# Criss-cross attention on eight cores: row tiles split eight ahead into the place of the row sums, four of them wholly on GpSimd

**Profiler page.** One profiled execution on the slowest core, in us unless ns is written; L12 is line 12 of the kernel. 1 busy time (PEld: TensorE's weight loads), 2 busy tenths in 40 slices (PEclk: granted clock), 3 DMA queues, 4 the chain that ended last, 5 costly groups with the idle time before them and its releaser, 6 DMA issues.

```text
span 543.2 us, 11916 instructions; the slowest of 8 cores (537.7 to 543.2 us)
## 1 busy us (share of the span) xinstructions
PE 403.3 (74%) x3984; PEld 247.7 (46%) x3984; DVE 405.4 (75%) x561; ACT 329.4 (61%) x631; POOL 208.9 (38%) x179
## 2 busy tenths in 40 slices
PE   0000000089999997998776769999999999999997
PEld 0000000073345542766675745555555555555553
DVE  0099978964457676688989889887877787797773
ACT  0000000003469999776677689888888888888882
POOL 0000000007064553418989984444434444453330
PEclk9999999999999999899999999999999999999999
DMA  7899999837998813601776858788788887888762
GB/s 216 307 335 340 344 339 340 271 106 230 330 343 305 282 62 75 237 2 40 234 231 217 230 173 220 245 233 238 226 233 233 233 235 233 231 238 231 232 203 86
DMA packets 33514, 124.11 MB, mean 228 GB/s; under 512 B 3760, under 2 KB 4528, under 8 KB 27184
## 3 DMA queue, kind: packets, MB, share of 16 engines
q1 hardware_dynamic: 31824, 121.65, 71.7%
q10 hardware_dynamic: 1632, 1.70, 1.2%
HBM read 106.56 MB, written 16.78 MB: 227 GB/s over the span
## 4 chain that ended last, share of the span: by engine, by line
PE 59%; DMA 14%; DVE 13%; ACT 6%; issue 5%; POOL 2%; ACTq 0%; DVEq 0%; POOLq 0%; SPq 0%
PE banks L647 20%; PE banks L492 10%; PE banks L651 10%; DVE region L872 8%; DMA tail<-x_chan_dram 6%; DMA scal<-bqk_dram 4%; PE banks L506 4%; DMA feed<-x_rows_dram 4%; PE banks L607 3%; PE banks L611 3%; PE banks L609 3%; ACT tail L747 3%; PE banks L467 2%; DVE parts L978 2%; POOL parts L429 1%
## 5 line engine op out<-in xcount | busy, mean ns | idle before, releaser
L429 POOL TENSOR_SCALAR parts<-feed,scal 128x1024 f16<-128x1024 f32 (+1 forms) x61 | 76.5, 1255 | 81.5 <-DMA feed<-x_cols_dram 77.6
L978 DVE SCALAR_TENSOR_TENSOR parts<-feed,scal,parts 128x1024 f16<-128x1024 f32 x61 | 93.0, 1529 | 7.4 <-POOL parts L429 6.8
L647 PE MATMUL banks<-wv_high,work 128*128 128x512 f16 x256 | 97.1, 379 | 0.4 <-ACT work L798 0.4
L647 PE MATMUL banks<-wv_low,work 128*128 128x512 f16 x256 | 97.0, 379 | 0.0
L607 PE MATMUL banks<-work,parts 128*128 128x64 f16 (+1 forms) x512 | 63.8, 201 | 16.3 <-DVE work L1048 6.5
L790 ACT ACTIVATE banks<-feed 64x512 f32<-64x512 f32 x128 | 75.4, 589 | 0.8
L473 PE MATMUL banks<-small,group_f 128*128 128x4 f32 x2 | 0.6, 352 | 94.7 <-DVE small L853 94.7
L780 ACT ACTIVATE banks<-region 128x512 f32<-128x512 f32 x64 | 68.3, 1068 | 1.7
L1066 DVE SCALAR_TENSOR_TENSOR resb<-banks,bias_out 128x512 f32<-128x512 f32 x64 | 44.1, 690 | 31.6 <-PE banks L651 30.7
L651 PE MATMUL banks<-wv_high,work 128*128 128x512 f16 x256 | 65.7, 379 | 0.0
L611 PE MATMUL banks<-work,parts 128*128 128x64 f16 (+1 forms) x512 | 63.8, 201 | 0.0
(11 more groups left out here) (149 smaller groups left out, 937.6 us busy)
## 6 DMA issues: line engine op xcount, KB each, us to landing
feed<-x_cols_dram SPq DMA_DIRECT2D x64, 512.0 KB, 5.3
region<-x_chan_dram SPq DMA_DIRECT2D x29, 1024.0 KB, 25.0
tail<-x_chan_dram SPq DMA_DIRECT2D x20, 1024.0 KB, 16.7
out_dram<-resb SPq DMA_DIRECT2D x64, 256.0 KB, 5.5
feed<-x_rows_dram SPq DMA_DIRECT2D x28, 512.0 KB, 4.6
region<-x_chan_dram SPq DMA_DIRECT2D x12, 256.0 KB, 17.7
region<-x_rows_dram SPq DMA_DIRECT2D x4, 512.0 KB, 8.0
resb<-wv_dram ACTq DMA_DIRECT2D x1, 1024.0 KB, 5.5
```

Of the source, the lines that this page charges most:

```text
L429: nc.gpsimd.tensor_scalar(x_high(f)[:, rows], tile_at(f)[:, rows], alpha, 1.0, ALU.mult, ALU.mult).then_inc(x_high_pool, 1)
L647: pe.matmul(out_bank[n % 3], y_high[n % 2][:, k * P:(k + 1) * P], right[:, k], start=False, stop=False, skip_group_check=True)
L978: nc.vector.scalar_tensor_tensor(out=low_parts_of, in0=x, scalar=alpha, in1=high, op0=ALU.mult, op1=ALU.subtract).then_inc(x_ready, 1)
```

**Old kernel.**

| what | value |
|---|---|
| measured time, 3 runs | 546.5, 562.05, 562.76 us |
| the profiled execution's own time | 544.75 us |
| its span (slowest of 8 cores) | 543.2 us |
| busy, share of the span | PE 74%, DVE 75%, ACT 61%, POOL 38% |
| busy in 280 to 290 us (row stage), of 10 us | PE 7.28, DVE 8.56, ACT 7.15, POOL 8.33 |
| busy in 420 to 460 us (column stage), of 40 us | PE 40.00, DVE 32.48, ACT 34.01, POOL 16.43 |
| granted TensorE clock, both stretches | 1.00 |
| row tiles, loading | 512 KB each, 4.6 us from issue to landing |

**Computes.**

```python
def _criss_cross(q, k, v):
    e_row = einsum('bchw,bchi->bihw', q, k)
    e_col = einsum('bchw,bcjw->bjhw', q, k)          # diagonal set to -inf
    attn = softmax(concatenate([e_row, e_col], axis=1), axis=1)
    a_row, a_col = attn[:, :w], attn[:, w:]
    return einsum('bihw,bchi->bchw', a_row, v) + einsum('bjhw,bcjw->bchw', a_col, v)

# x is (4, 512, 128, 128); q, k have 64 channels, v has 512
n = group_norm(x)                                     # 32 groups
x = x + _criss_cross(Wq n + bq, Wk n + bk, Wv n + bv)
```

**Patch.** Row tiles no longer have landing places of their own in `region` ahead of the feed: all go through the four slots of `feed`, so tile f is loaded when tile f - 4 has been split. The parts of a row tile go to `region`, where its sums stand later (`row_places`), the first eight to the places of tiles 16 to 23. GpSimd makes the high and low parts of tiles 0 to 3 during the column scores (three operations a tile), then the high parts of 4 to 7, then the parts of the bias product (`b_ready`), then the high part of tile 8, and only then the first `scale`. VectorE begins with tile 4 and is six tiles ahead in its list, ScalarE makes half of the high part of tiles 12, 16, 20, 24 and 28, nine tiles ahead in its list; GpSimd makes both halves of all other row tiles (before: of one in three).

```diff
@@ -47,12 +47,12 @@
...
     PIECED = 3
-    FEEDS, EARLY = 4, 4
+    FEEDS, EARLY, POOL_LOWS = 4, 8, 4
     RESB, BEHIND = 5, 2
...
     MASKS_AHEAD = 4
-    READY = 3
+    AHEAD = 1
     EARLY_ITEMS = 24
...
@@ -82,8 +82,8 @@
...
         assert x0 + HEAD_SLOTS * TILE <= p0 and EARLY * 2 * C <= HEAD_SLOTS * TILE
-        early_tile = [region[:, x0 + f * 2 * C:x0 + (f + 1) * 2 * C].rearrange("p (t c) -> p t c", t=2)
-                      for f in range(EARLY)]
+        assert x0 % (2 * C) == 0 and p0 % (2 * C) == 0
+        FIRST_EARLY, FIRST_PROB = x0 // (2 * C), p0 // (2 * C)
         p_row = region[:, p0:].rearrange("p (h v) -> p h v", h=OWN)
...
@@ -112,6 +112,8 @@
...
         places = [parts[:, 0], parts[:, 1], spare]
+        row_places = [split[:, 4 * C * f:4 * C * (f + 1)].rearrange("p (a t c) -> p a t c", a=2, t=2)
+                      for f in range(OWN // 2)]
         bias_out = sb("bias_out", [P, C], F32)
...
@@ -175,7 +177,6 @@
...
         last_in = [[sem(f"last_in{p}_{k}") for k in range(KC)] for p in range(PIECED)]
-        early_in = [sem(f"early_in{f}") for f in range(EARLY)]
         feed_in = [sem(f"feed_in{s}") for s in range(FEEDS)]
...
@@ -218,6 +219,8 @@
...
         x_ready = sem("x_ready")
+        x_early = sem("x_early")
+        x_scaled = sem("x_scaled")
         y_done = sem("y_done")
...
@@ -283,13 +286,20 @@
...
         def tile_at(f):
-            return early_tile[f] if f < EARLY else feed[:, (f - EARLY) % FEEDS]
+            return feed[:, f % FEEDS]
 
         def tile_in(f):
-            return early_in[f] if f < EARLY else feed_in[(f - EARLY) % FEEDS]
+            return feed_in[f % FEEDS]
 
         def wait_tile(eng, f):
-            eng.wait_ge(tile_in(f), 16 if f < EARLY else 16 * ((f - EARLY) // FEEDS + 1))
+            eng.wait_ge(tile_in(f), 16 * (f // FEEDS + 1))
+
+        def wait_split(eng, f):
+
+            if f < POOL_LOWS:
+                eng.wait_ge(x_early, f + 1)
+            else:
+                eng.wait_ge(x_ready, f - POOL_LOWS + 1)
 
...
@@ -297,14 +307,17 @@
...
         def pool_makes_both(f):
-            return f < READY or f < ROW_PAIRS and f % 3 == 0 or f >= ROW_PAIRS
+            return f < AHEAD + EARLY or f % 4 != 0 or f >= ROW_PAIRS
 
...
         def place_of(f):
-            return places[(f - ROW_PAIRS) % 3]
+
+            if f < EARLY:
+                return row_places[FIRST_EARLY + f]
+            return row_places[f] if f < ROW_PAIRS else places[(f - ROW_PAIRS) % 3]
 
...
@@ -312,13 +325,16 @@
...
 
-        def wait_parts_free(eng, f, t=1):
-
-            if f < ROW_PAIRS:
-                if f >= 3:
-                    eng.wait_ge(y_done, 2 * (f - 3) + t + 1)
-            else:
+        def wait_place_free(eng, f):
+
+            if f >= ROW_PAIRS + 3:
                 eng.wait_ge(y_done, sums_before(f - 2))
+            elif FIRST_PROB <= f < ROW_PAIRS:
+                eng.wait_ge(p_turned, 2 * (f - FIRST_PROB) + 2)
+            elif FIRST_EARLY <= f < ROW_PAIRS:
+                eng.wait_ge(y_done, 2 * (f - FIRST_EARLY) + 2)
+            elif EARLY <= f < FIRST_EARLY:
+                eng.wait_ge(score_done, ALL_SCORES)
 
...
@@ -359,17 +375,16 @@
...
             sp.wait_ge(qk_done, ITEMS)
-            for f in range(EARLY + FEEDS):
+            for f in range(FEEDS):
                 tile_load(f)
 
-            for f in range(EARLY + FEEDS, ROW_PAIRS + FEEDS):
-                sp.wait_ge(x_ready, f - FEEDS + 1)
+            for f in range(FEEDS, ROW_PAIRS + FEEDS):
+                wait_split(sp, f - FEEDS)
                 tile_load(f)
...
                 if f < TILES:
-                    sp.wait_ge(x_ready, f - FEEDS + 1)
-
+                    wait_split(sp, f - FEEDS)
                     sp.wait_ge(out_seeded, n + 1)
...
@@ -424,7 +439,7 @@
...
                 wait_tile(pool, f)
-                wait_parts_free(pool, f)
+                wait_place_free(pool, f)
                 rows = slice(0 if pool_makes_both(f) else 1, 2)
...
@@ -433,7 +448,13 @@
...
             pool.wait_ge(q_turned, OWN_ITEMS)
-            for f in range(READY):
+            for f in range(POOL_LOWS):
+                high(f)
+                pool.wait_ge(x_high_pool, f + 1)
+                nc.gpsimd.tensor_scalar(tile_at(f), tile_at(f), alpha, 1.0, ALU.mult, ALU.mult).then_inc(x_scaled, 1)
+                pool.wait_ge(x_scaled, f + 1)
+                nc.gpsimd.tensor_tensor(x_low(f), tile_at(f), x_high(f), ALU.subtract).then_inc(x_early, 1)
+            for f in range(POOL_LOWS, EARLY):
                 high(f)
...
@@ -443,15 +464,20 @@
...
             LEAD = 3
+            for f in range(EARLY, AHEAD + EARLY):
+                high(f)
             for b in range(LEAD):
                 scale(b)
-            for f in range(READY, ROW_PAIRS):
-                if (f - READY) % 2 == 0:
-                    scale((f - READY) // 2 + LEAD)
+            for f in range(AHEAD + EARLY, ROW_PAIRS):
+                if f % 2 == 0:
+                    scale((f - AHEAD - EARLY) // 2 + LEAD)
+                if f == ROW_PAIRS - 1:
+                    for b in range(ROW_BANKS - 2, ROW_BANKS):
+                        scale(b)
                 high(f)
...
                 high(f)
-            for b in range((ROW_PAIRS - READY + 1) // 2 + LEAD, ROW_BANKS + LEAD):
+            for b in range(ROW_BANKS, ROW_BANKS + LEAD):
                 scale(b)
...
@@ -619,7 +645,7 @@
...
                 pe.wait_ge(p_ready, b + 1)
-                pe.wait_ge(x_ready, h // 2 + 1)
+                wait_split(pe, h // 2)
                 if h >= ROW_SUM_BANKS:
...
@@ -631,7 +657,7 @@
...
                 pe.wait_ge(p_ready, b + 1)
-                pe.wait_ge(x_ready, f + 1)
+                wait_split(pe, f)
                 pe.wait_ge(y_seeded, n + 1)
...
@@ -765,7 +791,7 @@
...
                 wait_tile(act, f)
-                wait_parts_free(act, f, 0)
+                wait_place_free(act, f)
                 nc.scalar.activation(x_high(f)[:, 0], tile_at(f)[:, 0], ACT.Copy, scale=alpha
...
@@ -814,8 +840,8 @@
...
                     high_probs(f // 2 + 1)
-                if f + READY < ROW_PAIRS and not pool_makes_both(f + READY):
-                    high_row(f + READY)
+                if f + AHEAD + EARLY < ROW_PAIRS and not pool_makes_both(f + AHEAD + EARLY):
+                    high_row(f + AHEAD + EARLY)
                 keep_rows(f)
...
@@ -1024,7 +1050,7 @@
...
             part(nc.vector.tensor_tensor(shift2[:, OWN:2 * OWN], neg_m, other_top, ALU.subtract))
-            split_rows(0)
+            split_rows(POOL_LOWS)
             dve.wait_ge(join_act, 1)
...
@@ -1049,13 +1075,12 @@
...
             low_probs(0)
-            for f in range(1, READY):
-                split_rows(f)
+            split_rows(POOL_LOWS + 1)
             for f in range(ROW_PAIRS):
...
                     low_probs(f // 2 + 1)
-                if f + READY < ROW_PAIRS:
-                    split_rows(f + READY)
+                if f + POOL_LOWS + 2 < ROW_PAIRS:
+                    split_rows(f + POOL_LOWS + 2)
 
...
```

**Outcome.** Change in run time: +6.2%.

The changed kernel took 589.09 us, the median of 4 runs; its two lowest, which agree, took 579.4 and 580.51 us, beside 545.23 and 546.5 us of the kernel before. The ratio is 1.0625, 95% interval 1.0556 to 1.0694: slower. The profiled execution took 579.4 us; its span is 577.9 us, 34.7 more than the 543.2 us of before.

The account below looks back on a forecast made before the run. The prediction took VectorE's splits to bound the kernel where the change acts. It added 12 us for the join and 16 for four rounds, less 5 and 3: 20 us on 546.5, so 566 us, range 551 to 582.

Parts of the forecast that it names:

- The late join: Join ahead of the row stage: bias parts near 244 us instead of 226, first scaling near 255, 12 us later.
- The bias products: TensorE's list ahead of the join's first swap: twelve products, some 3 us, with VectorE awaiting that swap until about 247.5.
- The first row tile: Ahead of the join: GpSimd starts on it at 217.4 us; four tiles split in advance end near 237.
- The round over ScalarE: Row stage, ScalarE's half ahead of keeping sums: about 13 us per four tiles against 9; four rounds cost 16 us.
- the two amounts that were to come back: Row stage: 5 us back over the last eleven tiles and 3 us over the first ones, subtracted from the added time.
- the first tiles, split in advance: Start of the row stage: tiles already split before it give 3 us back.
- the last eleven: End of the row stage: these tiles go at TensorE's pace, 1.8 us, and give 5 us back.
- VectorE, freed: Row stage: the change takes away four splits, about 7 us of VectorE's time.
- VectorE's splits hold the row stage: Row stage before the change: splits take 1.85 us a tile, 27 tiles kept in 62 us, while products need less.

**Why the direction was right and the size wrong.**

**Main cause.** The changed kernel's span is 34.7 us longer (577.9 us against 543.2), and this is made of waits in engines' lists, not of work. The join starts late, because GpSimd makes the parts of the bias product only behind its early splits. In the row stage, once in four tiles, ScalarE waits for the load of a tile whose high part it makes half of, and the keeping of TensorE's sums stands behind that in its list. With the bias parts made first, the three scalings ahead of tile 8's high part and no half tiles on ScalarE, and all else of the change kept, the time fell from about 580 to 553 us, beside 544 to 546 us of the kernel before; 12.4 us came back ahead of the row stage and 13.8 us in it, 26.2 of the 34.7.

**The late join: foretold, and right in its path.** The prediction had the bias parts ready near 244 us, VectorE's first step of the join at 247.5 and the first scaling near 255, 12 us late. The trace has 240.9, 247.00 and 253.6; the first scaling came 10.7 us late and the first sums were kept 12.2 us late. Making the bias parts first brought the ratio to the kernel before from 1.0625 to 1.0478 and the first kept sums 8.9 us forward. Making the three first scalings ahead of tile 8's high part shortened the way from the join's first step to the first kept sums from 13.4 to 9.0 us; its effect on the time, 1.0587 against 1.0625, is within the intervals.

**The bias products took longer than reckoned, and luck hid it.** The prediction gave the twelve products 3 us. They took 2.8 us in the kernel before and in the run with the bias parts made first, but 5.2 us in the changed kernel (241.19 to about 246.4), at a granted clock of 0.50 from 241 to 246 us, after TensorE had waited 7.04 us for the bias parts. The first row tile had reached GpSimd 2.8 us earlier than the prediction took it to (214.62 us, not 217.4), so the bias parts were ready 3 us earlier than foretold. The two errors cancelled: that the join's first step came at 247.0 as predicted is in part luck.

**The round over ScalarE: foretold, and right in kind and nearly in size.** A round is four row tiles, from one of ScalarE's waits for a load to the next: keeping sums, a product, the high and low probabilities, VectorE's split, the load that this split releases, and ScalarE's half. The prediction had about 13 us for four tiles against 9 before; measured are 13.9 against 9.5, over tiles 3 to 19 55.4 us against 38.0, so 17.4 us where it had 16. Its terms were less exact: a tile's product with the wait ahead of its keeping took about 2.9 us instead of 1.5, at the lower clock, with the turning behind it hidden; from the end of the releasing split to the start of the half it took 5.8 us where the prediction had a load of 4.6; the split took 1.24 instead of 1.8. With GpSimd making those halves, so that ScalarE waited for no load, the same sixteen tiles took 41.6 us and the ratio of the times to the kernel before fell from 1.0625 to 1.0418.

**What failed: the two amounts that were to come back.** The prediction took off 3 us for the first tiles, split in advance, and 5 us for the last eleven, which were to go at TensorE's pace, and so came to 20 us in sum. Instead the first three tiles cost another 3.7 us (keeping of tile 0 to that of tile 3: 9.4 us against 5.7), and the last twelve cost 0.4 (27.4 against 27.0). These two terms, 6.7 and 5.4 us off, are 12.1 of the 14.7 us between the 20 foretold and the 34.7 measured in the span; the rest is 1.4 in the rounds, 0.2 in the join and 1.0 behind the row stage.

- At the start, the step missed is that the first round is already there: ScalarE's half of tile 12 stands ahead of keeping tile 3, and waited 4.44 us for its load. The prediction counted four rounds where five waits stand in the list. Tiles split in advance help nothing while the sums' banks are not emptied. With GpSimd making all the high parts these three tiles took 4.5 us.
- At the end, tiles 22 to 27 did go fast, 1.3 to 1.9 us each. Then came a gap of 6.8 us between the keepings of tiles 27 and 28, where the kernel before has 4.1. Tile 31's parts go where the last probabilities lie, so GpSimd waits with them until these are turned, and its list behind it with the next scaling is late too. Putting VectorE's split of tile 31 one place later closed that gap to 1.8 us but opened one of 6.7 us ahead of tile 30, where the next scaling came late. On the slowest core the last twelve tiles took 27.5 us, so the wait moved and the price stayed; on the median of the eight cores they took 25.4 us instead of 27.1. So, as the traces read, GpSimd's list at the end of the stage keeps the larger part of what was to come back, and VectorE's order the smaller.

**VectorE, freed, did not matter.** It was 16.6 us less busy in the row stage, and the stage 21.5 us longer. The prediction began from the reading that VectorE's splits hold the row stage before; from 258 to 310 us of that trace VectorE was busy 47.50 of 52 us, but GpSimd 49.51, so GpSimd had even less room than VectorE. With the rounds and the late join gone, GpSimd is the bound: with all high parts on it, it is 20.00 us busy of 20, 2.57 us a tile, and with no half on ScalarE the last twelve tiles took 31.9 us where the change has 27.4. This is not GpSimd's own work alone: a scaling and two high parts take 5.13 us there, and would take about 3.3 with no split of VectorE beside them (an estimate, from 1.04 us of a scaling and 1.13 of a high part in the changed kernel's trace). With the three edits and VectorE's last split moved as well, the kernel still takes 1.0133 times the time of before (1.0085 to 1.0180); its row stage is 77.7 us long against 70.7. That this rest is GpSimd's pace beside VectorE and the end of the stage is read from the traces; no run gave GpSimd less to do.

**Left open: the clock's own share.** The granted clock was 0.79 in the row stage after and 1.00 before, and TensorE's busy time rose by 12.1 us (66.6 against 54.5). Only the part of it that lay on the chain of waits cost time. In the join that was 2.4 us, the bias products' 5.2 against 2.8. In the row stage one tile's products lie on each round: 24 of them at 0.105 us instead of 0.055 are 1.2 us, some 6 us in five rounds, an estimate. No run held the clock up with the waits left in, so this share is argued and not shown; it came back together with the waits.

**What to carry to other kernels.**

Working further ahead helps only if every engine's list is moved with it: ask of each item that was pulled forward what it waits for, how many steps of lead its load has (here one split of VectorE's list, against 5.8 us from that split's end to the load's use), and what stands behind it in the same list. Work put "into an idle stretch" must also leave in time for what stands behind it there: 19 us of early splits and 4.6 us of high parts held 2.6 us of bias parts and, through them, the join. And a time that is to be given back later is a forecast of its own: look for the next wait (the banks, the place, the next engine) before subtracting it.

**What the runs showed of the hardware.**

- TensorE's clock fell to its lower level where it waited. Timeline of TensorE after, in the first row tile and in a later one:

```profile
257.66 0.31 PE L635 MATMUL banks<-work,region 128*128 128x128 f16 x1
257.77 0.31 PE L637 MATMUL banks<-work,region 128*128 128x128 f16 x1
257.87 0.31 PE L633 MATMUL banks<-work,region 128*128 128x128 f16 x1
...
333.04 0.22 PE L633 MATMUL banks<-work,region 128*128 128x128 f16 x1
333.10 0.22 PE L635 MATMUL banks<-work,region 128*128 128x128 f16 x1
333.15 0.22 PE L637 MATMUL banks<-work,region 128*128 128x128 f16 x1
```

  A product follows the last by 0.105 us at the lower level (1.2 GHz; granted 0.50 from 257 to 258 us) and by 0.055 us at the upper (2.4 GHz; granted 1.00 from 333 to 334 us). The lower level came after waits: granted 0.50 from 241 to 246 us, behind 7.04 us without bias parts, and 0.50 from 285 to 288 us, behind a wait of 6.6 us for a keeping. With the waits of the rounds gone the granted clock was 1.00 from 276 to 296 us. The Trainium skill, TensorE: Matmul & The Clock Gate, section "What you observe", has 107 ns and 56 ns between 128-wide products for the two states; this trace agrees.
- GpSimd's and VectorE's operations held each other up. In the run without halves on ScalarE, 12 of the 13 scalings of the row stage that overlapped a split of VectorE took 2.0 us each, and the six that overlapped none took 1.03 to 1.04 us. In the change, five scalings that a split overlapped by 0.4 to 0.6 us kept their 1.04 us. VectorE's split took 1.28 us alone and 1.88 or 2.06 us in most cases beside GpSimd. The Trainium skill, SBUF — State Buffer, section "Who interferes with whom", says that a VectorE instruction with two SBUF inputs contends with a GpSimd instruction that reads SBUF, and that one of them blocks for the whole of the other. That each could lose 0.6 to 1.0 us beside the other fits the contention; whether one always blocks for the whole of the other these times do not settle.
